# Logit sums of an octet held in spare PSUM columns in place of an SBUF tile

## The diff under test

The tile `adcw` held, per octet, eight sums and eight products with the cutoff in SBUF (128 partitions, 2 x 8 float32). In the message stage these 16 values now lie in the first PSUM bank of the octet's pair, four columns behind the 452 (4 x 113) that the gather of one group fills. Nothing else moves: the same instructions in the same order, with the same waits. `adcw` stays for the overflow path, which the change leaves alone.

```diff
+        def adcw_ps(m):
+            at = 512 * (4 + m % 2 * 2) + GROUP * GW + 4
+            return banks[:, at:at + 4 * GROUP].rearrange("p (i s) -> p i s", i=2)
...
-                V.tensor_reduce(adcw[:, v, 0, 0:of], prod[:, v, 0:of, :], AX.X, ALU.add).then_inc(S["added"], 1)
+                V.tensor_reduce(adcw_ps(m)[:, 0, 0:of], prod[:, v, 0:of, :], AX.X, ALU.add).then_inc(S["added"], 1)
                 if m:
                     take_rest(m - 1)
                 dve.wait_ge(S["added"], m + 1)
-                V.tensor_tensor(adcw[:, v, 1, 0:of], adcw[:, v, 0, 0:of], recs[:, :, FEAT], ALU.mult).then_inc(S["adcw_made"], 1)
+                V.tensor_tensor(adcw_ps(m)[:, 1, 0:of], adcw_ps(m)[:, 0, 0:of], recs[:, :, FEAT], ALU.mult).then_inc(S["adcw_made"], 1)
                 dve.wait_ge(S["adcw_made"], m + 1)
                 V.tensor_tensor(gated_r[:, v, 0:of, 0:FEAT], recs[:, :, 0:FEAT],
-                                adcw[:, v, 1, 0:of].rearrange("p (s o) -> p s o", o=1).to_broadcast([LANES, of, FEAT]), ALU.add).then_inc(S["gated_made"], 1)
+                                adcw_ps(m)[:, 1, 0:of].rearrange("p (s o) -> p s o", o=1).to_broadcast([LANES, of, FEAT]), ALU.add).then_inc(S["gated_made"], 1)
```

## The program it belongs to

```python
gate = jax.nn.silu(edge_attr @ W1.T + b1) @ W2.T + b2
ei = emb[atom_z[src]]
ej = emb[atom_z[dst]]
adapt_logit = jnp.sum(ei * (ej @ adaptW.T), axis=-1, keepdims=True)
gate = gate + adapt_logit
cw = jnp.where(distances < CUTOFF, 0.5 * (jnp.cos(jnp.pi * distances / CUTOFF) + 1.0), 0.0)
mj = node_mult[dst]
msg = gate * h[dst] * (cw * mj)[:, None]
agg = jax.ops.segment_sum(msg, src, num_segments=N)
```

## The kernel as it stood

| Profile of the kernel before | value |
|---|---|
| time of the profiled execution | 1918.54 us |
| span of its profile | 1916.8 us |
| busy over the span: TensorE, VectorE, ScalarE, GpSimd | 76%, 83%, 49%, 62% |
| 1500 to 1700 us: TensorE, VectorE, ScalarE, GpSimd busy | 157.65, 184.46, 102.83, 110.47 us |
| the same 200 us: granted TensorE clock, DMA share, moved | 1.00, 0.82, 244 GB/s |
| L1434 sum, mean of 163 | 418 ns |
| L1438 times cutoff, mean of 163 | 180 ns |
| L1440 add to the gate, mean of 163 | 1129 ns |
| L1443 times gathered features, mean of 163 | 561 ns |
| L1450 rest after the first part, mean of 163 | 568 ns |
| GpSimd L674 / L680, mean of 163 | 726 / 949 ns |

### One profiled run, no edit

How to read it: one execution, slowest core, us unless ns; L and a number is a source line. 1 busy time by engine, 2 the same in 40 slices (tenths; PEclk the granted TensorE clock), 3 DMA queues, 4 the chain that set the end, 5 groups by cost and what they waited for, 6 DMA issues and landing times. The chain is left out here.

```text
span 1916.8 us, 63914 instructions
## 1 busy us (share of the span) xinstructions
PE 1465.2 (76%) x21084; PEld 1204.5 (63%) x21084; DVE 1586.0 (83%) x6467; ACT 940.4 (49%) x2119; POOL 1181.3 (62%) x1191
## 2 busy tenths in 40 slices
PE   5877878788888888888887864768377777777770
PEld 4645666666666666666666653768366666666670
DVE  9788999989999999999999991230699999999996
ACT  0234666566566566565565652420155555555550
POOL 6377777777777777777777777100155555555550
PEclk9999888877777777778778776989699999999995
DMA  6697665566665665656666649946388888888860
GB/s 229 215 317 241 183 201 179 177 190 178 190 192 164 193 194 170 197 178 175 194 177 185 189 153 321 342 138 252 123 242 242 244 245 242 246 243 246 245 197 13
DMA packets 340944, 395.08 MB, mean 206 GB/s; under 512 B 48680, under 2 KB 286906, under 8 KB 340788
## 3 DMA queue, kind: packets, MB, share of 16 engines
q1 hardware_dynamic: 306468, 336.94, 57.9%
q10 hardware_dynamic: 7200, 33.95, 4.8%
q0 software_dynamic: 27120, 22.03, 3.9%
HBM read 230.09 MB, written 162.64 MB: 205 GB/s over the span
## 5 line engine op out<-in xcount | busy, mean ns | idle before, releaser
L659 POOL DMA_INDIRECT records<-rec_r,pos_r x810 | 844.9, 1043 | 286.1 <-issue 237.6
L737 ACT ACTIVATE edges_or_nodes<-banks 128x1024 fp8e4<-128x1024 bf16 x325 | 314.7, 1020 | 32.2 <-DMA ones_dram<-edges_or_nodes 20.1
L913 PEld LDWEIGHTS banks<-keys_or_work 128*128 128x128 bf16 x1300 | 137.3, 122 | 261.4 <-DVE keys_or_work L1287 251.9
L1287 DVE TENSOR_TENSOR keys_or_work<-iota_g,kcur 128x1024 bf16<-128x1024 bf16 x325 | 210.3, 688 | 110.1 <-DMA ones_dram<-keys_or_work 92.1
L913 PE MATMUL banks<-keys_or_work 128*128 128x128 bf16 x1300 | 181.3, 297 | 156.0 <-DVE keys_or_work L1287 155.8
L1002 PE MATMUL banks<-arena 125*128 125x81 bf16 x3900 | 260.2, 200 | 45.6 <-DVE meta_or_parts L1443 44.7
L1209 DVE SCALAR_TENSOR_TENSOR same<-brow_r,room_r,earlier 128x128 bf16<-128x128 f16 x810 | 276.0, 341 | 0.0
L674 POOL TENSOR_TENSOR room_or_got<-room_or_got 128x256 f32<-128x256 f32 (+1 forms) x163 | 118.4, 726 | 238.5 <-ACT room_or_got L788 238.5
L732 ACT ACTIVATE edges_or_nodes<-banks 128x512 bf16<-128x512 f32 (+1 forms) x163 | 96.5, 592 | 344.0 <-DMA adj_dram<-edges_or_nodes 286.3
L921 PE MATMUL banks<-ident,keys_or_work 128*128 128x128 bf16 x2600 | 238.7, 264 | 30.0 <-ACT edges_or_nodes L737 29.8
L1005 PE MATMUL banks<-arena 125*128 125x32 bf16 x3900 | 250.9, 178 | 0.0
(11 more groups left out here) (198 smaller groups left out, 2672.6 us busy)
## 6 DMA issues: line engine op xcount, KB each, us to landing
arena<-ones_dram SPq DMA_DIRECT2D x325, 256.0 KB, 3.1
ones_dram<-keys_or_work SPq DMA_DIRECT2D x162, 256.0 KB
ones_dram<-edges_or_nodes SPq DMA_DIRECT2D x162, 256.0 KB
records<-blank ACTq DMA_DIRECT2D x50, 663.0 KB, 8.8
arena<-records SPq DMA_DIRECT2D x325, 102.0 KB, 3.3
arena<-adj_dram SPq DMA_DIRECT2D x39, 832.0 KB, 7.7
brow_r<-bucket_dram SPq DMA_DIRECT2D x162, 160.0 KB
edges_or_nodes<-records SPq DMA_DIRECT2D x54, 465.0 KB
```

Of the source, the lines that this page charges most:

```text
L659: pool.indirect_dma_start(reach, bass.IndirectOffsetOnAxis(ap=pos_r[:, r, c:c + 1], axis=0), rec_r[:, r, c, :], None).then_inc(stored[r], 16)
L737: nc.scalar.activation(turned_s[:, k, p, :], turned_ps(p), ACT.Copy, saturate=False).then_inc(S["turn_copied"], 1)
L913: last = nc.tensor.matmul(counts_ps[:, PAIR_G * p + t // 2, :], hot[:, 2 * k + p, 1, :, t // 2 + t % 2 * 2], hot[:, 2 * k + p, 0, :, t // ...
L1287: V.tensor_tensor(hot[:, g, :, :, :], iota_g[:, :, :].rearrange("p (o l) s -> p o l s", o=1).to_broadcast([LANES, 2, LANES, GROUP]), keys. ...
```

## On the chip

The edit saved 2.6% of the run time.

The kernel after the change takes 1868.71 us (median, 1867.82 to 1870.81), beside 1918.36 us before: ratio 0.9739, 95% interval 0.971 to 0.9769, 49.7 us faster. The profiled execution took 1868.21 us, with a span of 1866.5 us. The new function shifts the lines behind it by five: the sum is L1439 (was L1434), its product with the cutoff L1443 (L1438), the gate addition L1445 (L1440), the message L1448 (L1443), the rest L1455 (L1450); on GpSimd the multiply is L679 (L674) and the last split L685 (L680); on ScalarE the copy of the gathered values is L793 (L788), the first part L800 (L795), the second L806 (L801); on TensorE the gather is L1007 and L1010, the scatter L1030.

What follows compares the result with a forecast made beforehand. The prediction took the two-octet loop over the gather as the bound: 2.74 us plus 0.06 of waits, 2.80 an octet; 0.24 us less over about 157 octets gives 38 us, so 1881 us, range 1862 to 1901.

Steps and rivals of the forecast that it cites:

- about 0.59 us less in the gate addition, and only part of it kept: VectorE's gate addition in the message stage: 1.15 us falls to 0.56 per octet, but only 0.24 us of it stays.
- the new bound is the loop over the gather: Message stage: the gather of octet m+2 waits for the message of m, then copy, sum and VectorE lead to the next message.
- this loop: From one message over the gather to the message two octets later: 5.48 us for two octets, 2.74 each.
- 0.06 us an octet for the waits between GpSimd's split and the rest: GpSimd's last split will meet VectorE's rest, both of whose operands are in SBUF; one must wait, 0.06 us an octet.
- the 2.80 predicted: Octet period in the message stage after the change: 2.74 us plus 0.06 us of waits, 2.80 us.
- the predicted 38: Gain in us over the message stage: 0.24 us times about 157 octets.
- that only the gate addition's operand brings the gain: Message stage: the gate addition gets a PSUM operand and so no longer stands still beside GpSimd, 0.59 us less per octet.
- a small cost: VectorE's sum and product, 8 results each: PSUM should cost them some hundredths of a us at most.
- The way to no gain: Gate addition stays at 1.15 us, PSUM accesses add 0.02 us an octet, kernel 1922 us; chance of slower 0.04.

## Afterwards

### Why the prediction was right, and where its steps were not

**What the gain is.** The kernel went from 1918.4 to 1868.7 us because VectorE's gate addition is no longer held up by GpSimd, and because the small product in front of it, which would have taken over the stall, no longer can be either: neither has two inputs in SBUF any more. Before, the gate addition (384 elements) took 1.15 us in place of 0.56, because it stood still until GpSimd's last split had ended and needed about 0.42 us from there. With that GpSimd instruction cut from 392 to 192 elements and nothing changed on VectorE, the addition again ended 0.41 us after it and took 0.80 us. With its second input in PSUM it takes 0.55 us right beside GpSimd. The Trainium skill states this rule (SBUF — State Buffer, "Who interferes with whom"): a VectorE instruction with two SBUF inputs contends with a GpSimd instruction that reads SBUF, and one with at most one SBUF input, outside the two-port modes, does not. By that rule the gate addition is freed by its input alone, though its other input and its output stay in SBUF, and the traces agree: 0.55 us.

**Step right: about 0.59 us less in the gate addition, and only part of it kept.** The addition's mean fell by 0.576 us, 94 us over the stage. The octet's period fell from 3.03 to 2.74 us, and the message stage from 494.9 to 447.0 us. (The prediction calls the instruction a multiply-add, and says that it lies inside GpSimd's split; it is an addition, and only its start lies there. The sum does not rest on either.)

**Step right: the new bound is the loop over the gather.** The prediction said that the message of one octet lets the gather two octets later start, which leads over the copy, GpSimd's multiply and the sum back to a message. With half of the logit's products left out, which took 0.41 us from the multiply and the sum together, the two-octet loop fell by 0.41 us, from 5.40 to 4.99 us, and the kernel took 1833.7 us; DMA then moved 294 GB/s, more than the 271 it moves after the change.

**Term mis-sized: this loop.** The prediction put it at 5.48 us for two octets, 2.74 each. It is 5.34 us, 2.67 each: with GpSimd's split shortened in the changed kernel, message to message over two octets took exactly that, and the kernel 1863.8 us. Most of the difference is one gap, from the start of the sum to the start of VectorE's rest (the message less its first part) behind it, read in the trace of before as 0.45 us (1605.17 to 1605.62):

```profile
1605.05 0.54 ACT L795 ACTIVATE arena<-meta_or_parts 128x392 bf16<-128x392 f32 x1 [0.73 <-DVE meta_or_parts L1443]
...
1605.62 0.57 DVE L1450 TENSOR_TENSOR room_or_got<-meta_or_parts,arena 128x392 f32<-128x392 f32 x1
```

There the rest waited for ScalarE's first part, which ran until 1605.59 us. After the change ScalarE is done earlier and the gap is 0.34 us (1603.66 to 1604.00), 0.055 us an octet less.

**Term put without a reason: 0.06 us an octet for the waits between GpSimd's split and the rest.** With the split shortened the period fell by 0.07 us, from 2.74 to 2.67. That the two are so near is luck. Half of the 0.07 is the usual rhythm; the other half comes from eight octets in which the rest starts behind the split and takes 1.06 to 1.15 us in place of 0.56; with the shorter split there are two, of 0.72 and 0.80 us. In all the period is 0.06 us shorter than the 2.80 predicted. That is 10 us over 163 octets, and with the predicted 38 it makes the stage's 47.9.

**Step wrong: that only the gate addition's operand brings the gain.** The prediction took the sum's place in PSUM for nothing but a small cost. With the product moved to PSUM and the sum left in SBUF, the kernel took 1917.4 us, beside 1919.6 us before: no gain. The 8-element product then has two SBUF inputs; in every second octet GpSimd got in ahead of it and it took 0.88 us in place of 0.17. With the sum moved and the product left in SBUF it took 1910.7 us. The two halves bring 0 and about 9 us, together 50. The reason is the loop: it spans two octets, and 5.34 us with one stall of 0.71 us make 6.05, 3.03 us an octet, just the period before. That the forecast time came near all the same is luck: the change happened to move both. The trace of before had the sign of it: in 3 of its 163 octets the product took 0.91 us, and the gate addition behind it 0.56.

```profile
1432.83 0.90 POOL L680 TENSOR_TENSOR arena<-room_or_got,arena 128x392 bf16<-128x392 f32 x1 [0.94 <-ACT arena L801]
1432.85 0.91 DVE L1438 TENSOR_TENSOR adcw<-adcw,arena 128x8 f32<-128x8 f32 x1
...
1433.79 0.56 DVE L1440 TENSOR_TENSOR room_or_got<-arena,adcw 128x384 f32<-128x384 f32 x1
```

**The way to no gain** (the addition stays slow because its other input and its output in SBUF are enough to be held up) did not happen: 163 gate additions have a median of 554 ns and none is over 556 ns.

### What to carry to other kernels

When a VectorE instruction is slower than its like of the same size, look for the GpSimd instruction whose end it follows by a fixed time; putting one of its two inputs in PSUM frees it even if the input has 8 columns. Do it for every two-SBUF-input instruction on that path at once, the tiny ones too, since the stall goes to the next one that meets GpSimd. An instruction that keeps two inputs in SBUF, as the rest does here, still holds GpSimd up or is held up by it. Work out a new bound from the gaps of the rhythm that will follow, and ask of every gap taken from the old trace whether the instruction waited for something that will then be done.

### What the runs showed of the hardware

- An instruction of 8 elements can cost 0.88 us: what counts is whose SBUF reads it meets. The Trainium skill (SBUF — State Buffer, "SBUF: two separate sides") says that whichever of the two starts first gets the pair of ports for the whole instruction and the other fully blocks. That agrees with the gate addition, with GpSimd's split (1.29 us in place of 0.94 when it started in the middle of VectorE's), and with the 0.88 us. What is held up still ends 0.13 to 0.15 us sooner than if its whole time began at the other's end: the gate addition needs 0.42 of its 0.56 us from there, the product 0.03 of 0.17, the split 0.76 of 0.90.
- The recorded starts do not tell who reads first: before the change the 8-element product started at 1600.03 us, 0.01 us after GpSimd's split, and took 0.17 us, while at 1432.85 us, 0.02 us after the split, it took 0.91. In the first case GpSimd lost 0.05 us (0.95 against 0.90 us with only the sum moved to PSUM, where the product has one SBUF input).
- PSUM cost VectorE next to nothing here: the gate addition took 554 ns with one input in PSUM and 557 ns undisturbed with both in SBUF, and the sum 426 ns written to PSUM, 418 ns to SBUF.
- GpSimd's product of float32 pairs took 0.46 us for 128 elements and 0.72 to 0.73 us for 256, so halving it saved only a third.
